# Transposing a layer's 8-bit tokens by DMA from DRAM instead of on TensorE

**Profiler page.** How to read it: one execution, slowest core, us unless ns; L and a number is a source line. 1 busy time by engine, 2 the same in 40 slices (tenths; PEclk the granted TensorE clock), 3 DMA queues, 4 the chain that set the end, 5 groups by cost and what they waited for, 6 DMA issues and landing times. The chain is left out here.

```text
span 3165.4 us, 47610 instructions; the slowest of 8 cores (3156.7 to 3165.4 us)
## 1 busy us (share of the span) xinstructions
PE 3072.2 (97%) x18034; PEld 1552.7 (49%) x18034; DVE 1166.3 (37%) x1739; ACT 1038.8 (33%) x1019; POOL 402.8 (13%) x445
## 2 busy tenths in 40 slices
PE   6999999999999999999999989999996999999998
PEld 3444444444444444444444444444544656666664
DVE  4222222235222226666311105555437634332222
ACT  4010101022112224444211011111225667888890
POOL 0000000011111110000111102222210011010003
PEclk9999999999999999999999999999998999999999
DMA  8867666768998888888899836665733333332216
GB/s 204 165 154 158 145 155 153 158 148 199 211 218 186 186 192 198 191 193 186 199 210 218 181 111 202 205 192 193 240 134 100 94 107 102 95 88 61 64 58 200
DMA packets 133515, 510.89 MB, mean 161 GB/s; under 512 B 15152, under 2 KB 15536, under 8 KB 117936
## 3 DMA queue, kind: packets, MB, share of 16 engines
q1 hardware_dynamic: 90672, 356.84, 34.8%
q0 software_dynamic: 40320, 142.62, 28.3%
q10 hardware_dynamic: 2304, 8.39, 0.9%
HBM read 566.52 MB, written 79.69 MB: 204 GB/s over the span
## 5 line engine op out<-in xcount | busy, mean ns | idle before, releaser
L323 PE MATMUL f_pg<-xnT,f_ring 128*128 128x512 bf16 x2816 | 638.1, 380 | 3.4 <-ACT xnT L385 3.4
L333 PE MATMUL f_pu<-xnT,f_ring 128*128 128x512 bf16 x2816 | 636.5, 379 | 0.4 <-DVE hdnT L490 0.4
L1071 ACT ACTIVATE a_pp<-a_psc 128x1024 bf16<-128x1024 f32 x544 | 554.0, 1023 | 158.6 <-PE a_psc L1041 135.7
L323 PEld LDWEIGHTS f_pg<-xnT,f_ring 128*128 128x128 bf16 x2816 | 275.5, 98 | 336.0 <-issue 6.0
L333 PEld LDWEIGHTS f_pu<-xnT,f_ring 128*128 128x128 bf16 x2816 | 275.3, 98 | 333.0 <-issue 0.8
L490 DVE SCALAR_TENSOR_TENSOR hdnT<-f_pu,c_us,f_sg 128x512 bf16<-128x512 f32 x176 | 132.2, 751 | 737.6 <-PE f_pu L333 731.2
L395 ACT ACTIVATE f_sg<-f_pg,c_gs 128x512 bf16<-128x512 f32 x176 | 120.9, 687 | 795.3 <-PE f_pg L323 794.9
L1020 PEld LDWEIGHTS a_pv<-vaug,a_pp 128*128 128x128 bf16 x4352 | 292.6, 99 | 157.9 <-issue 48.9
L1020 PE MATMUL a_pv<-vaug,a_pp 128*128 128x129 bf16 x4352 | 343.9, 222 | 22.2 <-DVE a_pp L1174 12.7
L747 PE MATMUL k_pg<-k_xqT,k_ring 128*128 128x512 bf16 x1536 | 339.6, 379 | 0.0
L1041 PE MATMUL a_psc<-a_q,kT 128*128 128x512 bf16 x1088 | 330.0, 386 | 9.5 <-DMA a_q<-q_scr 7.8
(11 more groups left out here) (83 smaller groups left out, 1901.7 us busy)
## 6 DMA issues: line engine op xcount, KB each, us to landing
f_ring<-gu_w POOLq DMA_DIRECT2D x176, 512.0 KB, 7.5
f_xw<-at_w SPq DMA_DIRECT2D x80, 1024.0 KB, 8.3
k_ring<-tern SPq DMA_DIRECT2D x128, 512.0 KB, 5.6
f_xw<-x_perm SPq DMA_DIRECT2D x32, 1024.0 KB, 6.5
f_ring<-dn_w POOLq DMA_DIRECT2D x64, 512.0 KB, 8.3
a_ring<-tern SPq DMA_DIRECT2D x64, 512.0 KB, 3.8
tern<-f_xqb SPq DMA_DIRECT2D x40, 512.0 KB, 9.0
f_xT<-xT_own SPq DMA_DIRECT2D x32, 512.0 KB, 7.8
```

What stands on the lines that cost most here:

```text
L323: mm = t.matmul(pg[E % 2][:], wt[:, dt, :], xnT[:, dt, tc * 512:(tc + 1) * 512], start=(dt == 0), stop=(dt == NDT - 1))
L333: mm = t.matmul(pu[E % 2][:], wt[:, dt, :], xnT[:, dt, tc * 512:(tc + 1) * 512], start=(dt == 0), stop=(dt == NDT - 1))
L1071: a.activation(pp[n % 4][:], psc[n % 2][:], AF.Exp).then_inc(s_exp, 1)
```

**Starting point.**

| what | value |
|---|---|
| median time of 3 runs | 3169.41 us |
| profiled execution, its own time | 3167.01 us |
| profiled span, slowest core | 3165.4 us |
| all cores | 3156.7 to 3165.4 us |
| TensorE (PE) busy | 3072.2 us, 97% |
| weight loads of TensorE (PEld) busy | 1552.7 us, 49% |
| VectorE (DVE) busy | 1166.3 us, 37% |
| ScalarE (ACT) busy | 1038.8 us, 33% |
| GpSimd (POOL) busy | 402.8 us, 13% |

**Task.**

```python
def bitlinear(x, W):
    sw = jnp.mean(jnp.abs(W)) + 1e-05
    Wq = jnp.clip(jnp.round(W / sw), -1.0, 1.0) * sw
    sx = 127.0 / jnp.clip(jnp.max(jnp.abs(x), axis=-1, keepdims=True), 1e-05, None)
    xq = jnp.clip(jnp.round(x * sx), -128.0, 127.0) / sx
    return jnp.einsum('bsd,od->bso', xq, Wq)

# attention: 16 query heads, 4 key/value heads of 128
q = apply_rope(bitlinear(x, Wq) ...); k = apply_rope(bitlinear(x, Wk) ...); v = bitlinear(x, Wv) ...
out = softmax(causal(q @ k.T * scale)) @ v
attn = bitlinear(out, Wo)

xn = layernorm(x)
x = x + attn(xn) + ffn(xn)     # ffn: down(silu(gate(xn) * gs) * up(xn) * us) * ds
```

**Patch.** The four plain loads of a chunk on SyncE's queue, the 64 transposes on TensorE and the 8 copies on ScalarE go away, with the buffers `xqt` and the two PSUM banks `ptr`. Instead ScalarE issues 16 transposing DMAs for a chunk, one for each block of 128 channels; each reads 512 tokens x 128 channels from `xq_scr` and writes 128 partitions x 512 straight into `xqT`. Those of chunk 0 are issued at the start of the stage. Those of chunk c + 1 are issued at the first group of chunk c, after the last matmul of chunk c - 1, whose buffer they overwrite. TensorE waits at the first group of a chunk for all 16 of its DMAs.

```diff
@@ -630,20 +630,13 @@
             pend += [gidx[("k", c, h)] + 1 for h in range(4)] + [gidx[("v", c, 3)] + 1] * 4
             if c < 4:
                 pend += [gidx[("q", c, h)] + 1 for h in range(16)]
-        def turn(pos, ng):
-
-            first = max(0, ng - 9)
-            at = [first + max(0, k - (ng == 8)) for k in range(8)]
-            return [k for k in range(8) if at[k] == pos]
-
         rope_no = {g: n for n, g in enumerate(g for g in groups if g[0] != "v")}
         v_no = {g: n for n, g in enumerate(g for g in groups if g[0] == "v")}
         st = ExitStack()
         s_w = [sem(f"k_w{i}") for i in range(8)]
-        s_xq = [sem(f"k_xq{i}") for i in range(4)]
-        s_cs, s_tr, s_ev, s_mm, s_rp, s_va, s_ad = (sem("k_cs"), sem("k_tr"), sem("k_ev"),
-                                                    sem("k_mm"), sem("k_rp"), sem("k_va"),
-                                                    sem("k_ad"))
+        s_xq = [sem(f"k_xq{i}") for i in range(2)]
+        s_cs, s_mm, s_rp, s_va, s_ad = (sem("k_cs"), sem("k_mm"), sem("k_rp"), sem("k_va"),
+                                        sem("k_ad"))
         s_dg, s_bc, s_tab, s_sc, s_v = (sem("k_dg"), sem("k_bc"), sem("k_tab"), sem("k_sc"),
                                         sem("k_v"))
         s_one, s_f = sem("k_one"), sem("k_f")
@@ -651,7 +644,6 @@
         with st:
             ring = [sb(f"k_ring{i}", [128, 16, 128], BF16, st) for i in range(8)]
             xqT = [sb(f"k_xqT{i}", [128, NDT, 512], BF16, st) for i in range(2)]
-            xqt = [sb(f"k_xqt{i}", [128, D], BF16, st) for i in range(4)]
             csr = sb("k_csr", [128, 1024], F32, st)
             tab = [sb(f"k_tab{i}", [128, 1024], F32, st) for i in range(2)]
             ra = [sb(f"k_ra{i}", [128, 512], F32, st) for i in range(2)]
@@ -660,16 +652,11 @@
             dg = sb("k_dg", [128, 512], F32, st)
             stokf = sb("k_stokf", [128, 32], F32, st)
             stokv = sb("k_stokv", [128, 32], F32, st)
-            ptr = [ps(f"k_ptr{i}", [128, 1024], BF16, st) for i in range(2)]
             pbc = ps("k_bc", [128, 512], F32, st)
             pgr = [ps(f"k_pg{i}", [128, 512], F32, st) for i in range(5)]
             with nc.Block() as block:
                 @block.sync
                 def _(e):
-                    def xq_load(tl):
-                        if tl >= 4:
-                            e.wait_ge(s_tr, 2 * (tl - 3))
-                        e.dma_start(out=xqt[tl % 4][:], in_=xq_scr[tl]).then_inc(s_xq[tl % 4], 16)
 
                     def q_store(c):
                         e.wait_ge(s_ad, rope_no[("q", c, NH - 1)] + 1)
@@ -677,8 +664,6 @@
                                     in_=qst[c % 2][:].rearrange("p b h q -> p b (h q)")
                                     ).then_inc(s_qs[c % 2], 16)
 
-                    for tl in range(4):
-                        xq_load(tl)
                     for c in range(8):
                         ng = 24 if c < 4 else 8
                         for k in range(ng):
@@ -687,10 +672,6 @@
                                 e.wait_ge(s_mm, pend[n - 8])
                             e.dma_start(out=ring[n % 8][:].rearrange("p a b -> p (a b)"),
                                         in_=tern[k]).then_inc(s_w[n % 8], 16)
-                            if c + 1 < 8:
-                                for j, at in enumerate((1, 3, 4, 4)):
-                                    if k == ng - 8 + at:
-                                        xq_load(4 * (c + 1) + j)
                         if 1 <= c <= 4:
                             q_store(c - 1)
                     e.wait_ge(s_qs[0], 32)
@@ -698,30 +679,17 @@
 
                 @block.tensor
                 def _(t):
-                    def transposes(T):
-                        tl, g = T // 2, T % 2
-                        t.wait_ge(s_xq[tl % 4], 16 * (tl // 4 + 1))
-                        if T >= 2:
-                            t.wait_ge(s_ev, T - 1)
-                        for j in range(8):
-                            tr = t.transpose(ptr[g][:, j * 128:(j + 1) * 128],
-                                             xqt[tl % 4][:, (g * 8 + j) * 128:(g * 8 + j + 1) * 128],
-                                             ident_bf[:])
-                        tr.then_inc(s_tr, 1)
-
                     def scale_rows(c):
                         t.wait_ge(s_dg, c + 1)
                         t.matmul(pbc[:], ones, dg[:], start=True, stop=True).then_inc(s_bc, 1)
 
-                    for T in range(8):
-                        transposes(T)
                     scale_rows(0)
                     for G, g in enumerate(groups):
                         m, c, h = g
                         pos = G - gidx[("k", c, 0)]
                         ng = 24 if c < 4 else 8
                         if pos == 0:
-                            t.wait_ge(s_ev, 8 * (c + 1))
+                            t.wait_ge(s_xq[c % 2], 16 * NDT * (c // 2 + 1))
                         if G >= 5:
                             p = groups[G - 5]
                             if p[0] == "v":
@@ -751,36 +719,32 @@
                         if c + 1 < 8:
                             if pos == 5:
                                 scale_rows(c + 1)
-                            for T in turn(pos, ng):
-                                transposes(8 * (c + 1) + T)
 
                 @block.scalar
                 def _(a):
-                    def evac(T):
-                        tl, g = T // 2, T % 2
-                        c = tl // 4
-                        a.wait_ge(s_tr, T + 1)
-                        a.activation(xqT[c % 2][:, g * 8:(g + 1) * 8,
-                                                (tl % 4) * 128:(tl % 4 + 1) * 128],
-                                     ptr[g][:].rearrange("p (a b) -> p a b", b=128),
-                                     AF.Identity).then_inc(s_ev, 1)
+                    def xq_loads(c):
+                        if c >= 2:
+                            a.wait_ge(s_mm, gidx[("k", c - 1, 0)])
+                        rows = xq_scr[4 * c:4 * c + 4].rearrange("b p f -> (b p) f")
+                        for dt in range(NDT):
+                            a.dma_start_transpose(out=xqT[c % 2][:, dt, :],
+                                                  in_=rows[:, dt * 128:(dt + 1) * 128]
+                                                  ).then_inc(s_xq[c % 2], 16)
 
                     a.activation(sqf[:], sqf[:], AF.Sqrt, scale=SCALE).then_inc(s_f, 1)
-                    for T in range(8):
-                        evac(T)
+                    xq_loads(0)
                     a.wait_ge(s_sc, 1)
                     for G, (m, c, h) in enumerate(groups):
                         pos = G - gidx[("k", c, 0)]
                         ng = 24 if c < 4 else 8
+                        if pos == 0 and c + 1 < 8:
+                            xq_loads(c + 1)
                         if m == "v":
                             tl = 4 * c + h
                             a.wait_ge(s_mm, G + 1)
                             a.activation(vaug[:, tl, :, 0:128],
                                          pgr[G % 5][:].rearrange("p (a b) -> p a b", b=128),
                                          AF.Identity, scale=stokv[:, tl:tl + 1]).then_inc(s_va, 1)
-                        if c + 1 < 8:
-                            for T in turn(pos, ng):
-                                evac(8 * (c + 1) + T)
 
                 @block.vector
                 def _(v):
```

**Estimate beforehand.** TensorE was taken to bound the stage where the change acts; 10 us lost at the start plus 42 in the short chunks minus 30 saved made 22 us slower, 3190 us, range 3130 to 3380.

**After the run.** Slower: a run takes 0.95% more time than it did.

| | before | after |
|---|---|---|
| profiled execution, its own time | 3167.01 us | 3193.03 us |
| profiled span, slowest core | 3165.4 us | 3191.4 us |
| ratio of the times after/before | | 1.0095, 95% interval [1.0075, 1.0115] |
| TensorE busy | 3072.2 us | 3028.4 us |
| ScalarE busy | 1038.8 us | 973.0 us |

The changed kernel is 0.95% slower: its two undisturbed runs took 3193.03 and 3201.91 us, 3197 us in the middle, against 3166.39, 3167.01 and 3169.41 us before; 3190 us had been forecast. Three disturbed runs (3633.81 us before; 3465.59 and 3545.47 us after, with one die at a lower granted clock) are left out of every comparison. TensorE and ScalarE are both less busy than before, and the time is longer all the same.

What follows compares the result with a forecast made beforehand.

Steps and rivals of the forecast that it cites:

- the start: Ahead of the first chunk, loads replace 10 us of transposes and 10.4 us of waiting, nothing hidden: about 10 us lost.
- the short chunks: Chunks 5, 6 and 7, with 28 us each, get their loads 14 us late: 42 us lost.
- the saving: On TensorE in the projections' stage, the 512 transposes take 40.2 us, some overlapping matmuls: 30 us saved.
- The time of a chunk's load: On 16 DMA engines, 8192 runs at 60 ns take 31 us; a short chunk's weights add some 11, 42 in all.
- The 31: Estimated time in us of one chunk's transposed load on the DMA engines, at 60 ns a run, without weights.
- The strongest way to a slow result: In the chunk loads, a 256-byte run costs as much as a whole packet: 92 us a chunk, 3430 us in total.

**Why the prediction was right, and which of its terms were not.**

The forecast was 3190 us, a change within 2%; measured was a ratio of 1.0095, 3197 us. The direction and the kind of loss were right: what the loads add is paid at the start and in the short chunks, where nothing hides it. That the sum came within 7 us is partly luck. Against the terms on one core, the start was put 8 us too low, the short chunks 17 us too high and the saving 5 us too high, and 10 us of losses were left out; these errors nearly cancel.

**The cause.** In this kernel a chunk of tokens is not loaded by its 16 transposing DMAs within the 28 us that a short chunk's matmuls last, and at the start, where no matmuls hide them, they take longer than the old loads and transposes. On one core the first matmul of the projections came 18.0 us later, the waits ahead of chunks 5 and 7 cost 25.4 us, matmuls at a lower granted clock after the waits 8.4 us, a late value evacuation 2.0 us; only 24.6 us of transposes were saved. That is +29.2 by terms, +27.2 in its span. It was shown by taking one side away: with the weights hardly reloaded the 16 DMAs of a chunk were issued in 21 us, the wait ahead of chunk 5 fell from 13.5 to 1.1 us, the one ahead of chunk 7 vanished, and the kernel took 0.999 of the time before. With plain DMAs of the same 256-byte runs in place of the transposing ones, the waits ahead of chunks 5 and 7 came down to 1.9 us.

**The saving** was put at 30 us of the 40.2 us that the profile shows for the transposes. Right in kind, a little high: a group of eight is listed as 0.61 us, but delays the next matmul by 0.44 us, and 56 groups in the loop are 24.6 us.

**The time of a chunk's load** was put at 31 us on the engines, by 60 ns for each 256-byte run, and 42 with the weights. (By its own row, 4.19 of 93.17 MB, the weights of a short chunk come to 13 us, not 11.) The number was near (26 to 35 us to issue on the slowest core, 34 us from the first issue to the first matmul at the start), but that is luck; the mechanism was not right. Alone a run takes 19 ns of an engine, so 512 of them 10 us. What sets the floor is ScalarE's queue, which the prediction did not count: about 1.3 us for each transposing DMA, whether it carries 512 tokens or 256, 21 us for 16. What adds to it is the weight traffic at that moment: with the weights hardly reloaded it was 21 us, in the changed kernel 22 to 41 us over the cores. How much it adds does not follow from the rate alone: with the issue moved into the full stream of weights, 153 to 227 GB/s, a load took anything from 24 to 72 us. Plain DMAs of the same runs took 19 to 26 us a chunk on the slowest core, and that kernel took 3158.83 us.

The Trainium skill, "DMA: Bandwidth & Descriptors", section "Queues, rings and completion order", says that each DMA engine takes turns between the queues it has work for, a packet at a time. The runs agree in so far as one stream delays the other: the same 16 DMAs took 21 us without the weights and 26 to 35 with them. No run shows the taking of turns itself. The skill's "Advanced Engine Details and Errata", section "X-Bar Transpose (TRN2)", calls transposing DMAs as fast as regular ones, with 350 to 400 GB/s expected. This case, with pieces of 512 tokens x 128 channels from one queue, does not agree: 2.1 MB in 21 us is 100 GB/s at best, and 60 to 80 on the slowest core of the changed kernel.

**The start** was put at 10 us lost, by 31 us of loading against 20 us of the old loads and transposes. The 31 left out that the stage only begins to issue some 4 us after the last matmul of the stage before, and that the stage's weight loads stretch the issue: 38 us against 20, so 18 us lost. Before, the token loads stood ahead of the weights in SyncE's queue; now the two queues compete. With all but two weight loads held back the first matmul came 24 us after the first issue instead of 34.

**The short chunks** were put at three waits of 14 us, 42 us. Two came, 13.5 and 11.9 us. Chunk 6 had none: its load took 27 us, and it was issued from 2288 us on, while TensorE still waited for chunk 5, until 2298 us. A late chunk lends time to the next: waits of this kind don't simply add up.

**Left out** were the clock after a wait (granted 0.84 in the 17 us after the start's wait, a mix of 1.2 and 2.4 GHz, and 1.00 in an undisturbed stretch), with 8.4 us of slower matmuls, and ScalarE's queue as a bottleneck: the value evacuations stand behind the issues, which cost 2.0 us here.

**The strongest way to a slow result**, a run of 256 bytes costing as much as a whole packet, 180 ns, and so 92 us a chunk, did not come in this kernel. Under a full stream of weights some loads came nearer to it: with the DMAs of chunks 1 to 4 alone, issued from the ninth group of a chunk on, a load took up to 65 us to issue on the slowest core (72 on another), TensorE waited 66.3 us there, and the kernel was at 1.017 of before.

**Was the cost only in what is not hidden?** Not only. With chunks 0, 5, 6 and 7 back on TensorE the waits ahead of them were gone, but the kernel was no faster than before (1.0007), since on the slowest core 47 us of issuing on ScalarE's queue held up the value evacuations and TensorE waited 15.5 us for them. On the two cores where the issue took only 33 and 34 us there was no such wait, and they were 10 and 13 us faster than before. So hidden DMAs can pay, but no placement that was tried made the whole kernel, the time of its slowest core, faster.

**What to carry to other kernels.**

Work that leaves a busy engine for the DMA is paid at the next place where nothing hides it: count the load of a stage's first tile and of its shortest tile against the time that is there, with the transfers that run beside it, and not against the average. A DMA's issue is work of the engine whose queue it stands in; whatever stands behind it in that queue, an evacuation for one, waits as long as the issue does, and the same 16 DMAs took from 21 to 72 us to issue here, with the traffic beside them.

**What was not expected of the hardware.**

- A transposing DMA holds the issuing queue for a median of 1.26 to 1.29 us with hardly any traffic beside it (smallest 1.12 us), and half as many tokens make it hardly shorter: 1.24 to 1.28 us for 128x256 elements instead of 128x512. A plain one of 512 tokens in the same 256-byte runs had a median of 0.54 us.
- Other traffic stretches the issue, and unevenly: the same 2.1 MB took 21 us as SyncE's queue moved next to nothing, 22 to 33 us beside 75 to 113 GB/s, 30 to 41 us beside 139 to 183 GB/s, and 24 to 72 us beside 153 to 227 GB/s, where eight of 32 loads stayed under 28 us.
- A run of 256 bytes took 17 to 23 ns of a DMA engine, by the time shown for its packets, in transposing DMAs nearly alone, and 21 to 42 ns beside weight loads (chunks 2 to 7 on all cores). In plain DMAs beside weight loads it took 18 to 21 ns.
